# Value products of a query tile in three groups, with embeddings and the second half of G between them

### Which function is being tuned?

```python
h = _L0_tok_ref(x, L0_tok_W, L0_tok_b, L0_tok_pos)      # patches @ W.T + b + pos
h = jnp.concatenate([h, txt], axis=1)
# attention of layernorm(h)
scores = jnp.einsum('bid,bjd->bij', q, k) * scale
prob = jax.nn.softmax(scores, axis=-1)
prob = jnp.where(mask, prob, 0.0)
out = jnp.einsum('bij,bjd->bid', prob, v)
return out @ Wo.T + bo
```

### What was edited?

The 27 value products of tile 0 are no longer one run behind the three embedding products: group 0 stands between embeddings 0 and 1, group 1 between embeddings 1 and 2 (in the third chunk there are only two embeddings). For tile 1, the first half of `G` is issued, then value group 0, then (behind the same wait for `xt_lo`) the second half of `G`, then groups 1 and 2. Nothing is added to or removed from the products themselves, and tile 2 stays as it was.

```diff
-            def queries(b, c, second=()):
+            def queries(b, c, hds=(0, 1)):
                 pe.wait_ge(xt_copied, 2 * (b * NC + c + 1))
-                for hd, bank in ((0, T2), (1, AUX)):
-                    if hd:
-                        for s, v in second:
-                            pe.wait_ge(s, v)
+                for hd in hds:
+                    bank = (T2, AUX)[hd]
...
-            def attend(b, c, j):
+            def attend(b, c, j, us=range(NC)):
...
-                n = 0
-                for u in range(NC):
+                n = 3 * TC * us[0]
+                for u in us:
                     pe.wait_ge(t_lo, NC * t + u + 1)
...
-                m.then_inc(o_ready, 1)
+                if us[-1] == NC - 1:
+                    m.then_inc(o_ready, 1)
...
                     embed(c, 0, AUX)
-                    pe.wait_ge(t_lo, NC * t + 1)
+                    attend(b, c, 0, [0])
                     embed(c, 1, T0)
+                    attend(b, c, 0, [1])
                     if c < NC - 1:
-                        pe.wait_ge(t_lo, NC * t + 2)
                         embed(c, 2, T1)
-                attend(b, c, 0)
+                    attend(b, c, 0, [2])
+                else:
+                    attend(b, c, 0)
...
-                    queries(bn, cn, [(xt_lo, pn + 1)] if has_next else [])
-                attend(b, c, 1)
+                    queries(bn, cn, [0])
+                attend(b, c, 1, [0])
+                if more:
+                    if has_next:
+                        pe.wait_ge(xt_lo, pn + 1)
+                    queries(bn, cn, [1])
+                attend(b, c, 1, [1, 2])
```

### Where does the old version spend its time?

How to read it: one execution, slowest core, us unless ns; L and a number is a source line. 1 busy time by engine, 2 the same in 40 slices (tenths; PEclk the granted TensorE clock), 3 DMA queues, 4 the chain that set the end, 5 groups by cost and what they waited for, 6 DMA issues and landing times.

```text
span 1225.2 us, 27782 instructions
## 1 busy us (share of the span) xinstructions
PE 1146.6 (94%) x8062; PEld 1107.1 (90%) x8062; DVE 933.2 (76%) x2390; ACT 567.4 (46%) x1174; POOL 459.5 (38%) x937
## 2 busy tenths in 40 slices
PE   6689999999999999999999996699999999999998
PEld 6589989999899899999999995599999999999998
DVE  4868778788787788788788654478888887878875
ACT  2333434333344344344334332667656666667652
POOL 3323333433334334344334333334424433434432
PEclk9799999999999999999999997799999999999999
DMA  5000000000000000000000000503020302203000
GB/s 153 1 1 1 2 1 1 1 1 0 1 1 0 1 0 0 1 0 0 1 0 0 1 1 10 155 19 98 26 93 21 101 24 90 89 29 97 26 21 29
DMA packets 38843, 33.59 MB, mean 27 GB/s; under 512 B 12195, under 2 KB 34419, under 8 KB 38771
## 3 DMA queue, kind: packets, MB, share of 16 engines
q1 hardware_dynamic: 38771, 32.86, 8.6%
HBM read 23.83 MB, written 9.02 MB: 27 GB/s over the span
## 4 chain that ended last, share of the span: by engine, by line
PE 58%; DVE 20%; issue 10%; ACT 7%; DVEq 2%; DMA 1%; POOL 1%; SPq 1%; ACTq 0%; POOLq 0%
PE ps L1188 23%; PE ps L1259 18%; PE ps L1402 8%; PE ps L1128 5%; DVE xn L796 3%; ACT gel L689 3%; DVE yb L1026 2%; PE ps L1193 2%; DVE h_lo L1002 2%; ACT PT_hi L614 1%; DVE PT_lo L922 1%; ACT h_hi L692 1%; DVE zs L881 1%; DVE st L884 1%; DVE yb L1011 1%
## 5 line engine op out<-in xcount | busy, mean ns | idle before, releaser
L1259 PE MATMUL ps<-V_hi,PT_hi 128*128 (+5 forms) x648 | 188.5, 291 | 0.0
L1259 PE MATMUL ps<-V_lo,PT_hi 128*128 (+5 forms) x648 | 186.4, 288 | 0.0
L1259 PE MATMUL ps<-V_hi,PT_lo 128*128 (+5 forms) x648 | 186.2, 287 | 0.0
L587 ACT ACTIVATE probs<-ps,smax 128x1101 f32<-128x1101 f32 (+1 forms) x72 | 84.9, 1180 | 210.9 <-DVE smax L856 210.9
L1402 PE MATMUL ps<-w_hi,h_hi 128*128 (+3 forms) x576 | 168.7, 293 | 0.0
L1402 PE MATMUL ps<-w_lo,h_hi 128*128 (+3 forms) x576 | 162.0, 281 | 0.0
L1402 PE MATMUL ps<-w_hi,h_lo 128*128 (+3 forms) x576 | 161.7, 281 | 0.0
L689 ACT ACTIVATE gel<-ps,b_cur 128x384 f32<-128x384 f32 (+1 forms) x192 | 106.3, 553 | 111.0 <-PE ps L1188 82.1
L1188 PE MATMUL ps<-xT_hi,G_hi 128*128 (+3 forms) x432 | 149.0, 345 | 1.3 <-DVE G_lo L841 1.3
L1188 PE MATMUL ps<-xT_lo,G_hi 128*128 (+3 forms) x432 | 142.9, 331 | 0.0
L1188 PE MATMUL ps<-xT_hi,G_lo 128*128 (+3 forms) x432 | 142.8, 330 | 0.0
(11 more groups left out here) (179 smaller groups left out, 2952.3 us busy)
## 6 DMA issues: line engine op xcount, KB each, us to landing
w_raw<-in_L_ffn_W SPq DMA_DIRECT2D x32, 512.0 KB, 5.3
out<-yb SPq DMA_DIRECT2D x64, 128.0 KB, 1.7
b_raw<-in_L_ffn_b SPq DMA_DIRECT2D x16, 128.0 KB, 5.9
img<-in_x SPq DMA_DIRECT2D x2, 784.0 KB, 5.4
posb<-in_L_tok_pos SPq DMA_DIRECT2D x1, 1024.0 KB, 8.9
Z<-in_txt SPq DMA_DIRECT2D x1, 616.0 KB
out<-yb SPq DMA_DIRECT2D x8, 77.0 KB
wq_sb<-in_L_attn_Wq SPq DMA_DIRECT2D x1, 256.0 KB, 6.2
```

Of the source, the lines that this page charges most:

```text
L587: act.activation(probs[0:r, 0:S].rearrange("p (a b) -> p a b", b=SW), scores[0:r], ACT.Exp, bias=smax[0:r, j, 2:3], scale=SCALE, accum_out ...
L1259: m = pe.matmul(ps[0:r, OB, 0:D], PT[0:kr, kt, 0:r], v_at(V, b, kt, kr), start=(n == 0), stop=(n == 3 * NT - 1))
```

### How long did it take before?

| what | value |
|---|---|
| time, median of 3 runs | 1233.78 us (1224.42 to 1235.52) |
| profiled execution, own time | 1226.91 us |
| its span | 1225.2 us |
| TensorE busy (matmul) | 1146.6 us, 94% |
| VectorE busy | 933.2 us, 76% |
| ScalarE busy | 567.4 us, 46% |
| granted TensorE clock, 180 to 300 us / 420 to 540 us | 1.00 / 0.97 |
| TensorE busy, 180 to 300 us | 118.05 of 120.00 us |
| TensorE waits before the embedding (L1193) for PT_lo (L922), 84 to 660 us | 8.0 us in 6 waits, longest 1.5 |
| one uninterrupted run of 27 value products (L1259) in the chain of waits, at 463.63 us | 3.23 us |

### What was expected?

TensorE was taken to bound the attention stage (busy 118.05 of 120 us). 7 us saved and 3.5 lost gave 3.5 to 4.5 us less: 1229.5 us, range 1218 to 1239 us, with 0.81 for within 1%.

### Faster or slower?

Run time went up by 1.8%.

| | before | after |
|---|---|---|
| time, median (4 runs each) | 1231.32 us | 1252.46 us (1251.7 to 1254.45) |
| ratio | | 1.0176 (95% interval 1.0148 to 1.0203) |
| span of the profiled execution | 1225.2 us | 1250.9 us |
| TensorE busy | 1146.6 us | 1179.5 us |
| mean granted TensorE clock | 0.972 | 0.950 |

A forecast was written before the change was run, and what follows sets the result against it.

The forecast's parts named there:

- hole and lowered clock stay: Embedding side, start of a batch: long waits for the first group of PT_lo (8.0 us in 6) remain; gain nothing.
- the switches: Going from fp32 embedding back to fp32r value products: five more per batch, seven batches, 0.10 us each, 3.5 us lost.
- The hole between the halves of G: TensorE's 0.34 us wait for the transposed tokens' low part closes behind nine value products; about 7 us over 21 chunks.
- The late third embedding: Third embedding comes about 2.2 us later; VectorE's last add slips up to 1 us, taken up by its 1.40 us wait.
- The way to a slower kernel that was named: Late third embedding pushes layernorm past slack and switches cost 0.2 us each: 7 + 7 lost against 7 saved, 1241 us.
- waits of the new tokens: In the 1241 us case, transposes of the new tokens wait 0.5 us in 14 chunks, behind a late layernorm.

### Why was the prediction wrong?

The forecast was 1229.5 us, a gain of a few microseconds; measured were 1252.46 us against 1231.32 us, a ratio of 1.0176 (1.0148 to 1.0203).

**The main cause is the granted clock of TensorE in the first chunk of each batch.** A hole of 1.3 us stands there before the first group of `PT_lo`, in the old order and in the new. Behind it the clock can fall to 1.2 GHz. In the old order the other embeddings and then 27 value products in one run followed, and each of the four falls lasted 3.4 us. In the new order embeddings stand between the value groups; six of six batches fell, five for 10.2 us and one for 6.8. The low clock there went from 13.6 to 58.0 us. Set beside the same chunk without a fall (11.05 us from its first embedding to the transposed tokens of the next batch, seen where batches were made 1.0 us longer), the six first chunks of the changed kernel are 26.1 us too long, where the old order lost 5.5 us to its four falls (10.6 us without one): 20.6 us. Three runs show it. With the hole filled by unused products and all else as in the change, no clock fell there in the profiled execution, and the time was that of the kernel before (1232.64 us, ratio 1.0002). With only the first chunk's embeddings put back it was 1230.62 us (0.9988). With hole and late embeddings kept but the 27 products in one run, three batches fell for 3.4 us each, and it was 1235.61 us (1.0035). Which property of the embeddings keeps the clock down, their fp32 type, their 49 rows or the break as such, no run separates.

**The step that failed: "hole and lowered clock stay".** The prediction saw both in the trace and took the low clock as a fixed price of the hole, the same in both orders. It has two factors. How long it lasts hangs on the work behind the hole, and also on how soon the fall comes: never 10.2 us in 17 falls ahead of one run of value products, 10.2 us in nine of ten falls with embeddings between. How often it comes is another matter, and timing has a part in it: with 1.0 us of unused work added to each batch, far from the hole, only two of six batches fell, and the kernel took 1243.78 us (ratio 1.0118, 1.0069 to 1.0166); its profiled span was 1241.2 us, that of the change without the added work 1250.9 us. In the changed kernel the last five batches that fell followed each other at 91.9 us and met the same timing each time. That this repetition is why all fell fits these two kernels, but is not proved. The Trainium skill, page "TensorE: Matmul & The Clock Gate", section "HAM oscillation — how this bites in real kernels", describes a loop in which a recurring wait of 3 to 5 us lowers the clock each time round, and names contiguous work as the cure. The traces here agree with the cure, with 58.0 us of low clock with the wait and none with it filled, but not with the size: the wait here is only 1.3 us, and it brought a fall in some batches and not in others.

**A term that was mis-sized: the switches.** The price was set at 0.10 us for each of 35 more switches, 3.5 us, from the slow first value product (0.22 us for a pace of 0.12), with nothing for the way in; with the 7 us saved that is 3.5 us less, and the forecast of 1229.5 us took off 4.3. In second and third chunks, where the clock is full, two more interposed embeddings cost 0.76 us and one more 0.39 us: 0.38 us each. About half lies on the embedding (0.63 us alone, where three in a row took 1.49), half on the value groups. Over 35 of them that is 13.3 us, more than the move of G wins.

**What was right.** The hole between the halves of G: forecast 7 us, measured 8.5 us (132.4 to 123.9 us over 21 chunks), and with that part alone the kernel was faster, 1226.03 us (0.995, interval 0.9925 to 0.9975), the best of all orders tried. The late third embedding makes no wait in the changed kernel, as forecast. The way to a slower kernel that was named, 1241 us, had switches of 0.2 us and waits of the new tokens; the first was still too small, the second did not come, and the clock was missing from it.

Sum: 20.6 from low clock, 13.3 from switches, 1.9 less for what the hole adds to a first chunk that doesn't fall (1.4 us instead of 1.7, in six batches), 8.5 won by G: 23.5 us of the 25.7 between the spans. The other 2.2 us lie ahead of these chunks and behind them: 1.9 us before the first, 1.7 us in the end of the attention stage, and 1.4 us less in the feed-forward stage.

### What carries over to other kernels?

When a trace shows a hole after which TensorE's clock falls, look at what will stand behind it, and not only at the hole: small fp32 products between groups of value products tripled the low stretch (3.4 to 10.2 us), and a fall then cost 4.6 us (15.65 us for the chunk instead of 11.05) behind a hole of 1.3 us. Fill or remove such a hole before moving work around it. An fp32 product laid alone between fp32r products is not free in itself: here 0.38 us each, so by this price a wait must be longer than that to be worth filling so (the waits between G's halves, about 0.4 us a chunk, were filled with fp32r work and paid).

### What did the runs show of the hardware that was not expected?

- The granted clock fell behind a hole of only 1.2 to 1.6 us in otherwise full work, in some batches (2 of 6) or in all (6 of 6) with the same hole; with the hole filled, in none of 6. It fell while TensorE was busy again, 0.9 us behind the end of a hole of 1.33 us (435.83 and 434.97 us) in the batch looked at.
- The low stretches behind these holes came in lengths of 3.4, 6.8 and 10.2 us only.
- With seven microseconds of unused work added the time was 1243.8 us instead of 1252.5 us (different comparisons, ratios 1.0176 and 1.0118, whose intervals just overlap); in the traces two batches fell instead of six.
- A single fp32 embedding (two instructions of 49 rows, 256 columns) takes 0.63 us between fp32r products and 0.50 us within a row of three.
